# Latent attention: scores and exponentials head by head in three rotating PSUM banks, rough pieces in three banks and dealt anew over the steps

## The edit

- The scores of a step are released head by head. The six matmuls write units u = 2s + h into banks 2, 3 and 4 in rotation, each head waits for the exponential of unit u - 3, and ScalarE takes one exponential of 128 x 512 for each head. Bank 5 is freed.
- Late pieces rotate through banks 7, 5 and 1, early ones through 0 and 5, and each waits for the maximum of the piece that last used its bank.
- The pieces are dealt anew: 26 late ones (2 in step 9, 4 in each of steps 10 to 15) and 6 early ones (steps 2 to 5). In a step half of them stand ahead of the values; in step 9 none.
- The block maximum and the transposes of the second block move from step 7 to step 6, the transposes behind the values. ScalarE copies the value sums of the last block (bank 6) after the first exponential of a pair and not before it, and the maximum copies of the next pair come in step 14 and not 13.

```diff
-    A, B, C = 0, 1, 7
+    NU = 2 * NS
+    A, B, C, E = 0, 1, 7, 5
...
-    LATE, EARLY = {9: 3, 10: 3, 11: 3, 12: 3, 13: 4, 14: 3, 15: 3}, {2: 1, 3: 2, 4: 3, 5: 2, 6: 2}
+    LATE, EARLY = {9: 2, 10: 4, 11: 4, 12: 4, 13: 4, 14: 4, 15: 4}, {2: 1, 3: 1, 4: 2, 5: 2}
...
-    piece_bank = lambda n: A if n >= NLATE else (B, C)[n % 2]
+    piece_bank = lambda n: (A, E)[n % 2] if n >= NLATE else (C, E, B)[n % 3]
+    out_bank = lambda i: (4, 6)[i % 2]
...
-        st_bank = lambda s, h: 2 + 2 * (s % 2) + h
+        st_bank = lambda s, h: 2 + (2 * s + h) % 3
+        freed_unit = lambda u: u - 2 if u > 2 else min(u - 1, 0)
...
-                            elif n > 1:
-                                pe.wait_ge(s_mx.handle, s_mx.at(2 * NPC * it + (n if n > NLATE else n - 1)))
+                            elif n > NLATE:
+                                pe.wait_ge(s_mx.handle, s_mx.at(2 * NPC * it + n - 1))
+                            elif n > 2:
+                                pe.wait_ge(s_mx.handle, s_mx.at(2 * NPC * it + n - 2))
...
-                    def scores_of(it, buf, s, free):
+                    def scores_of(it, buf, s, first):
...
-                        if not free:
-                            pe.wait_ge(s_p.handle, s_p.at(NS * it + s - 1))
                         qs, ks = slice(q * HB, (q + 1) * HB), slice(k * P, (k + 1) * P)
                         for h in range(2):
+                            u = 2 * s + h
+                            if not (first and u < 3):
+                                pe.wait_ge(s_p.handle, s_p.at(NU * it + freed_unit(u)))
                             for n, (kk, qq) in enumerate(((KH, QH), (KH, QL), (KL, QH))):
                                 ins = pe.matmul(bank(st_bank(s, h))[:, :], kk[USED, buf, h, ks], qq[USED, buf, h, qs], start=(n == 0), stop=(n == 2))
-                        ins.then_inc(s_st.handle, 1)
+                            ins.then_inc(s_st.handle, 1)
...
                             todo = pieces_of(s, last)
+                            before = 0 if s == TB + 1 else len(todo) // 2
...
-                            if s == 7:
-                                max_rows(it, 1)
                             if s == 8:
                                 denominators(2 * it)
-                            rough_scores(*near, todo[:1])
+                            rough_scores(*near, todo[:before])
...
                                 values_of(NS * it + s - 1, 2 * it + (s - 1) // TB, (s - 1) % TB)
-                            rough_scores(*near, todo[1:2])
+                            if s == 6:
+                                max_rows(it, 1)
+                            rough_scores(*near, todo[before:before + 1])
...
-                            rough_scores(*near, todo[2:])
+                            rough_scores(*near, todo[before + 1:])
...
-                        act.activation(PT[:, slot(k), :], banks(st_bank(s, 0), 2)[:, :], ACT.Exp, scale=MLA_SCALE).then_inc(s_p.handle, 1)
+                        for h in range(2):
+                            if h:
+                                act.wait_ge(s_st.handle, s_st.at(NU * it + 2 * s + 2))
+                            act.activation(PT[:, slot(k), h * HB:(h + 1) * HB], bank(st_bank(s, h))[:, :], ACT.Exp, scale=MLA_SCALE).then_inc(s_p.handle, 1)
...
                         for s in range(NS):
-                            if s == 0 and not first:
-                                out_copy(2 * it - 1)
...
                             exp_of(it, s, first and s < 3)
+                            if s == 0 and not first:
+                                out_copy(2 * it - 1)
...
-                                if s == 13:
+                                if s == 14:
                                     max_copies(it + 1, 1 - buf, 0)
...
+                            if s == 6:
+                                block_max(it, 1)
                             if s == 6 and not last:
                                 rotated(it + 1, 1)
-                            if s == 7:
-                                block_max(it, 1)
```

More of the change, by code:

```diff
@@ L1682, in mla_stage @@
     USED = slice(0, 1 + RD + DQL)
-    A, B, C = 0, 1, 7
+    NU = 2 * NS
+    A, B, C, E = 0, 1, 7, 5
     PIECES = [(t, h, c) for t in range(4) for h in range(2) for c in range(2)]
     NPC = len(PIECES)
-    LATE, EARLY = {9: 3, 10: 3, 11: 3, 12: 3, 13: 4, 14: 3, 15: 3}, {2: 1, 3: 2, 4: 3, 5: 2, 6: 2}
+    LATE, EARLY = {9: 2, 10: 4, 11: 4, 12: 4, 13: 4, 14: 4, 15: 4}, {2: 1, 3: 1, 4: 2, 5: 2}
     NLATE = sum(LATE.values())
-    assert NLATE + sum(EARLY.values()) == 2 * NPC and NLATE % 2 == 0
+    assert NLATE + sum(EARLY.values()) == 2 * NPC and NLATE % 3 == 2 and NLATE % 2 == 0
     def pieces_of(s, last):
@@ L1784, in first_rows @@
                         if b:
-                            sp.wait_ge(s_st.handle, s_st.at(NS * (b * NP1 - 1)))
+                            sp.wait_ge(s_st.handle, s_st.at(NU * (b * NP1 - 1)))
                         latent_queries(b, 0)
@@ L1790, in first_rows @@
                         if b:
-                            sp.wait_ge(s_st.handle, s_st.at(NS * b * NP1))
+                            sp.wait_ge(s_st.handle, s_st.at(NU * b * NP1))
                         latent_queries(b, 1)
@@ L1798, in pair @@
                         if not last:
-                            sp.wait_ge(s_st.handle, s_st.at(NS * it))
+                            sp.wait_ge(s_st.handle, s_st.at(NU * it))
                             for half in range(2):
@@ L1825, in sums @@
                                 between()
-                            pool.wait_ge(s_p.handle, s_p.at(TB * blk + k + 1))
+                            pool.wait_ge(s_p.handle, s_p.at(2 * (TB * blk + k + 1)))
                             if k == 1:
@@ L1923, in scores_of @@
                             pe.wait_ge(s_nm.handle, s_nm.at(2 * (2 * it + q + 1)))
-                        if not free:
-                            pe.wait_ge(s_p.handle, s_p.at(NS * it + s - 1))
                         qs, ks = slice(q * HB, (q + 1) * HB), slice(k * P, (k + 1) * P)
                         for h in range(2):
+                            u = 2 * s + h
+                            if not (first and u < 3):
+                                pe.wait_ge(s_p.handle, s_p.at(NU * it + freed_unit(u)))
                             for n, (kk, qq) in enumerate(((KH, QH), (KH, QL), (KL, QH))):
                                 ins = pe.matmul(bank(st_bank(s, h))[:, :], kk[USED, buf, h, ks], qq[USED, buf, h, qs], start=(n == 0), stop=(n == 2))
-                        ins.then_inc(s_st.handle, 1)
+                            ins.then_inc(s_st.handle, 1)
                     def values_of(step, blk, k):
-                        pe.wait_ge(s_p.handle, s_p.at(step + 1))
+                        pe.wait_ge(s_p.handle, s_p.at(2 * (step + 1)))
                         if k == 0:
@@ L1957, in up_projection @@
                         for k in range(NP1):
-                            ins = pe.matmul(bank(4 + i % 2)[:, 0:D], LA[:, k, i * P:(i + 1) * P], UV[:, k, :], start=(k == 0), stop=(k == NP1 - 1))
+                            ins = pe.matmul(bank(out_bank(i))[:, 0:D], LA[:, k, i * P:(i + 1) * P], UV[:, k, :], start=(k == 0), stop=(k == NP1 - 1))
                             if k == NP1 - 1:
@@ L1969, in pair @@
                                 pe.wait_ge(s_x.handle, s_x.at(TB * b))
-                            scores_of(it, buf, s, first and s < 2)
+                            scores_of(it, buf, s, first)
                             if after:
@@ L1980, in pair @@
                             if s == 0 and not last:
-                                pe.wait_ge(s_mx.handle, s_mx.at(2 * NPC * it + NLATE - 1))
+                                pe.wait_ge(s_mx.handle, s_mx.at(2 * NPC * it + NLATE - 2))
                                 project(it + 1, 0, 0)
-                            if s == 7:
-                                max_rows(it, 1)
                             if s == 8:
                                 denominators(2 * it)
-                            rough_scores(*near, todo[:1])
+                            rough_scores(*near, todo[:before])
                             if s == 0 and not first:
@@ L2001, in pair @@
                                 values_of(NS * it + s - 1, 2 * it + (s - 1) // TB, (s - 1) % TB)
-                            rough_scores(*near, todo[1:2])
+                            if s == 6:
+                                max_rows(it, 1)
+                            rough_scores(*near, todo[before:before + 1])
                             if not last:
                                 if s == 0:
-                                    pe.wait_ge(s_mx.handle, s_mx.at(2 * NPC * it + NLATE))
+                                    pe.wait_ge(s_mx.handle, s_mx.at(2 * NPC * it + NLATE - 1))
                                     project(it + 1, 0, 1)
@@ L2101, in exp_of @@
```

(4 more changed lines are left out.)

## The program it belongs to

```python
c_q = _rmsnorm(x @ Wq_down, q_norm_w)
q = (c_q @ Wq_up).reshape(b, s, H, HD).transpose(0, 2, 1, 3)
q_rope = _apply_rope((x @ Wq_rope).reshape(b, s, H, RD), cos, sin).transpose(0, 2, 1, 3)
c_kv = _rmsnorm(x @ Wkv_down, kv_norm_w)
k = (c_kv @ Wk_up).reshape(b, s, H, HD).transpose(0, 2, 1, 3)
v = (c_kv @ Wv_up).reshape(b, s, H, HD).transpose(0, 2, 1, 3)
k_rope = _apply_rope((x @ Wk_rope).reshape(b, s, H, RD), cos, sin).transpose(0, 2, 1, 3)
scale = (HD + RD) ** (-0.5)
scores = (jnp.einsum('bhqd,bhkd->bhqk', q, k) + jnp.einsum('bhqd,bhkd->bhqk', q_rope, k_rope)) * scale
attn = jax.nn.softmax(scores, axis=-1)
out = jnp.einsum('bhqk,bhkd->bhqd', attn, v)
out = out.transpose(0, 2, 1, 3).reshape(b, s, H * HD) @ Wout
```

## Where the time went without the edit

| | |
|---|---|
| time, median of 3 (lowest, highest) | 2251.79 us (2251.69, 2263.23) |
| span of the profiled execution | 2250.1 us |
| TensorE busy | 2000.6 us, 89% |
| VectorE, GpSimd, ScalarE busy | 1299.5, 865.4, 786.1 us |
| exponential, line 2110 | 256 of 1026 ns, 262.5 us |
| idle time of ScalarE before it | 402.1 us |
| TensorE busy in 1270 to 1350 us | 77.33 of 80 us |
| granted clock in 1270 to 1350 us | 1.00 |

### Profiler output for the unedited kernel

The page is one execution under the profiler, slowest core; times in us unless marked ns, Lnnn a source line. Parts: engine busy times, 40 slices in busy tenths (PEclk is TensorE's granted clock), DMA queues, the critical chain, the costliest instruction groups (busy, mean ns, idle before and its releaser), DMA issues. The chain is left out here.

```text
span 2250.1 us, 29291 instructions
## 1 busy us (share of the span) xinstructions
PE 2000.6 (89%) x8700; PEld 1242.8 (55%) x8701; DVE 1299.5 (58%) x2970; ACT 786.1 (35%) x1293; POOL 865.4 (38%) x684
## 2 busy tenths in 40 slices
PE   5899868888888799967599999999899999999987
PEld 5566635545554666646455555555565555555456
DVE  7322275777775722237466666666656666666525
ACT  1122244555555122213223333333413343433323
POOL 0344401231112044422036555556425555565631
PEclk9999969999999599989589999999999999999999
DMA  9111132232220811132321122122122222221101
GB/s 380 47 63 59 54 122 29 41 45 29 29 29 1 346 56 58 64 103 109 80 62 47 41 57 50 38 54 56 24 61 57 57 52 56 56 47 39 31 0 50
DMA packets 60568, 150.62 MB, mean 67 GB/s; under 512 B 12976, under 2 KB 18304, under 8 KB 58176
## 3 DMA queue, kind: packets, MB, share of 16 engines
q1 hardware_dynamic: 50208, 120.43, 20.4%
q0 software_dynamic: 9120, 24.92, 3.6%
q10 hardware_dynamic: 1152, 4.19, 0.5%
HBM read 68.95 MB, written 18.61 MB: 39 GB/s over the span
## 5 line engine op out<-in xcount | busy, mean ns | idle before, releaser
L1831 POOL TENSOR_TENSOR mla_PS<-mla_PS,mla_PT 128x1024 f32<-128x1024 f32 x192 | 457.5, 2383 | 223.2 <-ACT mla_PT L2110 220.6
L2253 DVE TENSOR_REDUCE mla_MXP<-PS 128x1 f32<-128x512 f32 x512 | 343.4, 689 | 242.5 <-PE PS L1910 236.9
L2110 ACT ACTIVATE mla_PT<-PS 128x1024 f32<-128x1024 f32 x256 | 262.5, 1026 | 402.1 <-PE PS L1929 399.5
L1938 PE MATMUL PS<-mla_PT,mla_CN 128*64 128x512 f32 x1024 | 275.3, 616 | 0.1
L1910 PE MATMUL PS<-mla_KH,mla_QH 113*128 113x512 f32 x512 | 216.2, 458 | 31.4 <-DMA mla_KL<-mla_SL 20.1
L521 DVE COPY moe_HT<-PS 128x512 f32<-128x512 f32 x92 | 63.7, 692 | 306.7 <-PE PS L644 300.9
L1929 PE MATMUL PS<-mla_QH,mla_KH 113*128 113x512 f32 x512 | 211.1, 412 | 1.0 <-ACT mla_QH L2097 1.0
L675 POOL DMA_INDIRECT moe_XS<-rows_in,moe_GI x96 | 93.5, 974 | 307.2 <-PE PS L630 171.6
L1929 PE MATMUL PS<-mla_QL,mla_KH 113*128 113x512 f32 x512 | 202.0, 395 | 0.0
L1929 PE MATMUL PS<-mla_QH,mla_KL 113*128 113x512 f32 x512 | 201.0, 392 | 0.0
L1910 PEld LDWEIGHTS PS<-mla_KH,mla_QH 113*128 113x128 f32 x512 | 90.7, 193 | 193.3 <-DVE mla_MXP L2253 123.6
(11 more groups left out here) (297 smaller groups left out, 3196.5 us busy)
## 6 DMA issues: line engine op xcount, KB each, us to landing
W<-in_W_dram SPq DMA_DIRECT2D x16, 2048.0 KB, 28.0
mla_QH<-mla_SH SPq DMA_DIRECT2D x64, 128.0 KB, 2.4
mla_KH<-mla_SH SPq DMA_DIRECT2D x64, 128.0 KB, 2.4
mla_QL<-mla_SL SPq DMA_DIRECT2D x64, 128.0 KB, 2.5
mla_KL<-mla_SL SPq DMA_DIRECT2D x64, 128.0 KB, 2.4
mla_KH<-mla_SH SPq DMA_DIRECT2D x64, 96.0 KB, 2.4
mla_KL<-mla_SL SPq DMA_DIRECT2D x64, 96.0 KB, 2.4
sums_Y<-rows_out SPq DMA_DIRECT2D x9, 512.0 KB, 6.3
```

The lines of the kernel that those rows point to most:

```text
L1831: pool.tensor_tensor(PS[:, :], PT[:, slot(0), :] if k == 1 else PS[:, :], PT[:, slot(k), :], ALU.add).then_inc(s_ps.handle, 1)
L1938: ins = pe.matmul(bank(6)[h * DKVL:(h + 1) * DKVL, :], CN[:, b, k, 0:DKVL], PT[:, slot(k), h * HB:(h + 1) * HB], start=(k == 0), stop=(k = ...
L2110: act.activation(PT[:, slot(k), :], banks(st_bank(s, 0), 2)[:, :], ACT.Exp, scale=MLA_SCALE).then_inc(s_p.handle, 1)
L2253: dve.tensor_reduce(MXP[:, n // NPC, c, h, t:t + 1], bank(piece_bank(n))[:, :], AX_X, ALU.max).then_inc(s_mx.handle, 1)
```

## Measured

Faster: a run takes 1.7% less time than it did.

The changed kernel takes 2213.56 us (2206.57 to 2221.23), against 2251.89 us before: 38.3 us less, a ratio of 0.9826 with a 95% interval of 0.9808 to 0.9845.

What follows compares the result with a forecast made beforehand. TensorE was taken as the limit in latent attention: 31.0 us of waits, less 4.4 kept, 2 for early pieces and 5 over 16 pairs, gave about 20 us gained, so 2232 us, range 2222 to 2247.

Steps and rivals of the forecast that it cites:

- the gain is made of removed waits: Latent attention: no matmul is removed, so time falls only by TensorE waits that go; three kinds, together 31.0 us, are attacked.
- a wait is worth its idle row: TensorE in latent attention: waits counted at their 31.0 us of idle time, less the 4.4 us wait that is kept.
- 7 us would come back: Losses set against the removed waits: 5 us over 16 pairs and 2 us for pieces ahead of the first pair.
- 0.3 us for each of 16 pairs: Steps 7 and 8: maximum copies just ahead of step 8's scores and GpSimd's addition ending near the denominators cost 5 us.
- a harmless price on ScalarE: Two half exponentials cost ScalarE more (0.59 us for a 512-wide copy against 1.03 whole), but it idles 402 us.
- The four more pieces ahead of the first pair: Ahead of the first pair: four more pieces, bound by their maxima, cost 2 us.
- the third bank only to show that VectorE keeps up: Late pieces: with a third bank, four a step at 689 ns ask 2.8 us of VectorE, under a 3.5 us step.
- moving the block maximum: Step 6, behind the values: the 1.26 us instruction should find GpSimd idle; the block maximum's waits were 9.9 us.
- values ahead of the first late piece hide the wait for key rows: Step 9: about 1.1 us of matmuls ahead of the key-row wait; of 11.9 us, the longest, 4.4 us, is kept.

## Afterwards

### Why the prediction was right in direction and half the size

The kernel became 38.3 us faster (ratio 0.9826, 0.9808 to 0.9845). The forecast was 20 us, 2232 us, and the time fell below the range that began at 2222 us. The main cause of the gain is that TensorE, which was busy 97% of a steady stretch of the latent attention (77.33 of 80 us), no longer waits for VectorE's maxima: a steady pair of heads takes 59.10 us in place of 61.27 us, and the twelve middle pairs together 27.0 us less. No single edit does it. Put into the old kernel alone, the new deal of the pieces gave 0.6% (2238.98 against 2252.50 us) and the release of scores and exponentials head by head 0.3% (2245.67 against 2251.53 us). Taken out of the new kernel (2213.56 us), the third bank for late pieces cost 0.8% (2231.41 us) and the early start of a step's first exponential 0.6% (2226.27 us).

**That the gain is made of removed waits: right.** The number of matmuls did not change (8700), the waits for block and piece maxima, 9.9 and 9.2 us before, are gone between 1150 and 2160 us, and the exponentials' extra 31.0 us on ScalarE cost nothing that shows.

**That a wait is worth its idle row: this step failed, and it is the largest term that was mis-sized.** The forecast took 26.6 us of idle rows as gone, charged 7 us back and had about 20 us. From the first rough piece of the latent attention to its last denominators (TensorE's sums of the exponentials) 37.1 us went: 25.4 us of idle time, and 11.7 us in which TensorE shows as busy, for the same matmuls. Those 11.7 us are in no row of waits; the rest of the miss, 25.4 against 19.6 us, is the charge of 7 us that did not come, less 5.6 us of waits for key rows that stayed, and idle time that went at places the forecast had not counted (2.0 us ahead of the first scores and 2.5 us of waits for GpSimd's sums among it). In a steady pair the idle time fell by 1.4 us (0.69 us for the block maximum and 0.55 us for a piece maximum gone, 0.41 to 0.27 us for the key rows), the pair by 2.17 us. Around a wait the matmuls also start further apart. The old kernel at the block maximum (start, duration):

```profile
1417.26 0.39 PE L1929 MATMUL PS<-mla_QH,mla_KL 113*128 113x512 f32 x1
...
1418.34 0.66 PE L1917 MATMUL PS<-C,mla_MB 128*128 128x128 f32 x4 [0.69 <-DVE mla_MB L2259]
...
1418.94 0.50 PE L1885 MATMUL PS<-mla_CTH,mla_GH 64*128 64x512 f32 x1
```

From start to start this is 1.08 and 0.60 us. In the new kernel the last scores before a group of other matmuls take 0.32 us and the transposes 0.41 us (1411.87 to 1412.28). So the row says 0.69 us and the place gave back 0.94 us; the first half of the pair (step 0 to step 8) agrees, 1.86 us less of which about 0.93 us is moved pieces. When the early release alone shortened this wait to 0.19 us, that half fell by 0.50 us, just the difference of the rows, so the extra goes with there being a wait and not with its length. At the piece maximum of step 13 the old kernel's rows are

```profile
1439.58 0.39 PE L1910 MATMUL PS<-mla_KH,mla_QH 113*128 113x512 f32 x1
1439.90 1.08 PE L1938 MATMUL PS<-mla_PT,mla_CN 128*64 128x512 f32 x4
1440.90 0.73 PE L1910 MATMUL PS<-mla_KH,mla_QH 113*128 113x512 f32 x2
1442.19 0.50 PE L1910 MATMUL PS<-mla_KH,mla_QH 113*128 113x512 f32 x1 [0.55 <-DVE mla_MXP L2253]
1442.52 0.40 PE L1929 MATMUL PS<-mla_QH,mla_KH 113*128 113x512 f32 x1
```

and the new kernel's

```profile
1434.61 0.61 PE L1915 MATMUL PS<-mla_KH,mla_QH 113*128 113x512 f32 x2
1435.15 1.08 PE L1944 MATMUL PS<-mla_PT,mla_CN 128*64 128x512 f32 x4
1436.16 0.73 PE L1915 MATMUL PS<-mla_KH,mla_QH 113*128 113x512 f32 x2
1436.73 0.39 PE L1935 MATMUL PS<-mla_QH,mla_KH 113*128 113x512 f32 x1
```

Without the values between them, four pieces take 1.94 us before (0.32 and 1.62) and 1.11 us after (0.54 and 0.57), 0.83 us less for a row of 0.55 us. The rule is not exact: in the old kernel, splitting only this step's pieces two and two gave 0.54 us a pair, no more than the row. The block maximum of the next pair took 0.46 us there in place of 0.17 us; whether the missing 0.3 us lies in that was not tried. The two places and the key rows come to 1.9 of the 2.17 us of a pair, and why matmuls start later around a wait stays open.

**That 7 us would come back: wrong, almost nothing did.** Steps 7 and 8 were charged with 0.3 us for each of 16 pairs. Over the latent attention, waits for ScalarE's two maximum copies ahead of the scores of step 8 went from 1.0 to 1.5 us in all and those for GpSimd's sums from 4.3 to 1.8 us. The danger was real, but the early release averts it: when a step's first exponential waited for both heads' scores, the waits for the copies grew to 9.5 us and the kernel took 2226.27 us. So the part of the change to which the forecast gave no gain, only a harmless price on ScalarE, is worth 0.6% here. The four more pieces ahead of the first pair were charged with 2 us. With two banks they do cost 3.1 us (21.64 against 18.50 us from first piece to first scores); with three the stretch takes 17.22 us, 1.3 us less than before, and the 2.0 us that TensorE waited there for piece maxima are gone. The forecast used the third bank only to show that VectorE keeps up.

**That moving the block maximum (VectorE's maximum over a pair's piece maxima, ahead of the transposes) to step 6 frees it: wrong in its cause.** With it back in step 7 the new kernel took 2209.72 us, no more than with it in step 6, and a pair 59.11 us. What removes the wait is the deal. Before, two piece maxima of step 6 stood ahead of the block maximum, which then met GpSimd's addition and ended with it, 1.25 us instead of 0.17 us long. With no pieces in step 6 it is done before the addition starts; the old kernel with the new deal alone, its maximum still in step 7, shows 0.15 us and a first half of 29.48 us in place of 31.28 us. What was read from the row, that it ends with GpSimd's addition, was right. The Trainium skill, SBUF — State Buffer, section SBUF: two separate sides, says that VectorE and GpSimd share a port pair as an exclusive lock for a whole instruction, also when the VectorE instruction has two SBUF inputs and GpSimd's reads SBUF. The traces agree: this instruction reads both inputs from SBUF, as the addition does, and it ended 0.01 us after the addition in the old kernel and 0.02 us after it when only the heads were released early; VectorE instructions with one input in SBUF and one in PSUM ran beside an addition at 0.65 us each (two in 1.29 us).

**That values ahead of the first late piece hide the wait for key rows: mostly wrong.** All but the longest wait, 7.5 of 11.9 us, was to go; the wait fell to 10.0 us, 4.3 us of it the single one that was kept. The forecast moved one end of the distance and not the other. The rows are sent by SyncE one after another:

```profile
1412.56 0.61 SPq L1775 DMA_DIRECT2D mla_QH<-mla_SH  x1
...
1417.88 1.17 SPq L1779 DMA_DIRECT2D mla_KH<-mla_SH  x2
1419.09 1.23 SPq L1779 DMA_DIRECT2D mla_KL<-mla_SL  x2
```

Twelve issues at about 0.65 us end 7.8 us after the first, and a piece follows 9.6 us after the first (1422.14); in the old kernel it is 9.6 us too (1416.71 to 1426.36). The piece was put 1.0 us of values later, but step 7 became shorter by the wait and the transposes that left it, so the chain had about as little time as before. Two runs fit this: with block maximum and transposes put back into step 7 the wait for key rows was 7.5 us in 8 waits, in place of 10.0 us in 14; with the new deal alone in the old kernel it was 14.5 us.

**What remains.** From the first rough piece to the last denominators 37.1 us went: 27.0 us in the twelve middle pairs, 1.3 us ahead of the first scores, the rest in and between the first and last pairs of the sequences, where piece and block waits of 0.5 to 0.8 us went as well. The rest to 38.3 us is within the spread of the runs (2206.57 to 2221.23 us), whose mean granted clock was between 0.939 and 0.945. How the 10.1 us at the ends of the sequences divide among the edits was not tried.

### What to carry to other kernels

When the busiest engine stops for short waits, price a wait by the distance from start to start of the instructions around it, compared with the same instructions where nothing waits: here 0.94 us for a row of 0.69 us and 0.83 us for one of 0.55 us. Take the difference as an upper bound, as removing the second wait by itself gave 0.54 us. A smaller, earlier release on an engine with idle time is not free of value: look for the work queued behind it in order (here two copies that the next scores need) before calling it neutral. And when a consumer is moved later to hide a wait, find the first instruction of the chain that feeds it and ask whether that moved too.

### What was not expected of the hardware

- A VectorE instruction on 128 x 8 elements with both inputs in SBUF took 0.17 us or up to 1.26 us, by whether it started before or during a GpSimd addition of 2.4 us.
- Rough pieces against their maxima, each 0.69 us long by its row: with two banks TensorE started two every 1.57 us, at a granted clock of 0.50; with three, 26 pieces and the transposes took 17.22 us at the same clock, 0.66 us a piece. In this stretch TensorE waited 11 times for a maximum with two banks, 2.4 us in all, and not once with three.
